# A four-layer graph network on one core: edge loads, row gathers and the node table moved within the setup, and the cell stage's one-hot to sources stored with its four cells innermost

## What was changed

The edge arrays, `dst` and `edge_weight` in the ranks' layout and `src` are loaded by 13 transfers of ScalarE's queue in the first block, the former in pieces of 112 and 15 rows in place of 127. Rows are listed before the ranks; the node product follows at once; the ranks' stage holds the store of the node table and the 49 gathers, and its two subtractions of time parts go from GpSimd to VectorE. The fields of the gathered rows are worked out after it. In the cell stage `to_src` lies as features by cells, compared with a copy of the counts laid out the same way.

```diff
+    edges = {key: sb(key + "_raw", [SLOTS, g.row_run], F32 if key == "len" else I32) for key in ("src", "dst", "len")}
+    edges["win_raw"], edges["win_time"] = sb("win_raw", [S, P * K], I32), sb("win_time", [S, P * K])
+    edges["dst_i"] = sb("dst_i", [P, S, K], I32)
+    edges["row_i"], edges["base"] = sb("row_i", [SLOTS, NW], I32), sb("base", [SLOTS, NW])
...
+def load_edge_arrays(act, g, edges):
+
+    ins, E, L = g.ins, g.E, g.row_run
+    full = E // L
+    of = {"src": ins["src"], "dst": ins["dst"], "len": ins["edge_weight1"].rearrange("n o -> (n o)")}
+    act.wait_ge(g.raw_padded, 3)
+    for key in ("dst", "src", "len"):
+        for a, b in ((0, 112), (112, full)):
+            act.dma_start(edges[key][a:b, :], of[key][a * L:b * L].rearrange("(p n) -> p n", n=L)).then_inc(g.raw_in, 16)
+        act.dma_start(edges[key][full:full + 1, 0:E - full * L], of[key][full * L:E].unsqueeze(0)).then_inc(g.raw_in, 16)
+    act.dma_start(edges["win_raw"][:], ins["dst"].rearrange("(s n) -> s n", n=P * K)).then_inc(g.win_in, 16)
+    act.dma_start(edges["win_time"][:], ins["edge_weight"].rearrange("(s n) -> s n", n=P * K)).then_inc(g.win_in, 16)
+    act.dma_start(edges["dst_i"][:], ins["dst"].rearrange("(s p k) -> p s k", p=P, k=K)).then_inc(g.win_in, 16)
+    act.dma_start(g.t["src_i"][:, 0:g.S, :], ins["src"].rearrange("(s p k) -> p s k", p=P, k=K)).then_inc(g.src_in, 16)
+
+
...
 @@ load_and_lay_out
+    edges = room()
...
+            pool.memset(t["zeros"][:], 0.0).then_inc(pool_step, 1)
+            pool.wait_ge(pool_step, 5)
...
         def _(act):
+            load_edge_arrays(act, g, edges)
             act.wait_ge(squared, 1)
...
             link = Chain(dve, chain)
+            pad_edge_arrays(dve, g, edges)
...
 @@ windows
-            sp.dma_start(raw[:], ins["dst"].rearrange("(s n) -> s n", n=L)).then_inc(loaded, 16)
-            sp.dma_start(time[:], ins["edge_weight"].rearrange("(s n) -> s n", n=L)).then_inc(loaded, 16)
-            sp.dma_start(dst_i[:], ins["dst"].rearrange("(s p k) -> p s k", p=P, k=K)).then_inc(loaded, 16)
+            for a, z in ((0, 112), (112, P)):
+                sp.dma_start(g.xa.rearrange("(p j) c -> p j c", p=P)[a:z], edges["xa"][a:z, :, :]).then_inc(g.xa_stored, 16)
             sp.wait_ge(ready, 1)
...
-            for j in range(2):
-                pool.wait_ge(rounded, j + 1)
-                pool.tensor_tensor(x, x, parts_of(j), ALU.subtract).then_inc(taken, 1)
+            for w in range(NW):
+                pool.sem_inc(tick, 1)
+                pool.indirect_dma_start(out=edges["got"][:, w, :], out_offset=None, in_=g.edge_rows[:, :],
+                                        in_offset=bass.IndirectOffsetOnAxis(ap=edges["row_i"][:, w:w + 1], axis=0))\
+                    .then_inc(g.rows_gathered, 16)
 
         @block.scalar
...
+            dve.wait_ge(rounded, 1)
+            dve.tensor_tensor(x, x, parts_of(0), ALU.subtract).then_inc(taken, 1)
...
 @@ rows_of_windows, now list_rows and fields_of_rows
-            sp.wait_ge(padded, 3)
-            for key in ("dst", "src", "len"):
-                sp.dma_start(raw[key][0:full, :], of[key][0:full * L].rearrange("(p n) -> p n", n=L)).then_inc(loaded, 16)
-                sp.dma_start(raw[key][full:full + 1, 0:tail], of[key][full * L:E].unsqueeze(0)).then_inc(loaded, 16)
...
-            pool.wait_ge(stored, 16)
-            pool.wait_ge(listed, 1)
-            for w in range(NW):
-                pool.sem_inc(tick, 1)
-                pool.indirect_dma_start(out=got[:, w, :], out_offset=None, in_=edge_rows[:, :],
-                                        in_offset=bass.IndirectOffsetOnAxis(ap=row_i[:, w:w + 1], axis=0))\
-                    .then_inc(gathered, 16)
...
 @@ attend_by_cells
-        to_src = [sb(f"to_src{b}", [SLOTS, CELLS, C], BF16) for b in two]
+        to_src = [sb(f"to_src{b}", [SLOTS, C, CELLS], BF16) for b in two]
+        source_of = sb("source_of", [SLOTS, C, CELLS], BF16)
...
-                    ins_ = pe.matmul(tally_ps[:, at * D:(at + 1) * D], to_src[r][:, i, :], to_dst[r][:, i, :], start=True, stop=True)
+                    ins_ = pe.matmul(tally_ps[:, at * D:(at + 1) * D], to_src[r][:, :, i], to_dst[r][:, i, :], start=True, stop=True)
...
-                act.copy(to_src_f[r][:, 0:len(cells(c)), :], to_src[r][:, 0:len(cells(c)), 0:P]).then_inc(to_src_out, 1)
+                act.copy(to_src_f[r][:, 0:len(cells(c)), :], to_src[r][:, 0:P, 0:len(cells(c))].rearrange("p c k -> p k c")).then_inc(to_src_out, 1)
...
-                dve.tensor_tensor(to_src[r][:, 0:m, :], rows(t["count_b"][:], m), bcast(at(0), C), ALU.is_equal)
+                dve.tensor_tensor(to_src[r][:, :, 0:m], source_of[:, :, 0:m], rows(at(0), C), ALU.is_equal)
...
+                    dve.tensor_copy(source_of[:], bcast(t["count_b"][:], CELLS)).then_inc(sources_laid, 1)
...
 @@ first_layer
-    with ExitStack() as ph:
-        xa = sb(ph, "xa_sb", [P, NB, C])
-        node_linear(g, "xa", x, [(t["Wn1_node"], t["L0_gnn_bn1"], xa)])
-        to_table(g, [(g.xa, xa)])
-    g.clear_semaphores()
...
 @@ gnn
-            room_for_cells(g, lay)
             with ExitStack() as first:
-                windows(g, first)
-                g.clear_semaphores()
-                load_edges(g, first, False)
-                g.clear_semaphores()
-                rows_of_windows(g, first)
+                with ExitStack() as early:
+                    load_and_lay_out(g, ctx, room)
+                    split_weights(g)
+                    g.clear_semaphores()
+                    list_rows(g)
+                    node_linear(g, "xa", g.t["x_sb"], [(g.t["Wn1_node"], g.t["L0_gnn_bn1"], g.edges["xa"])])
+                    g.clear_semaphores()
+                    windows(g)
+                    g.clear_semaphores()
+                    fields_of_rows(g)
                 first_layer(g, first)
                 slot_terms(g)
             g.clear_semaphores()
```

More of the change, by code:

```diff
@@ L92, in _, with room_for_edges @@
                     pool.sem_clear(s)
-def load_and_lay_out(g, ctx):
+def room_for_edges(g, keep, early):
+    nc, NB, NW, S, E, t = g.nc, g.NB, g.NW, g.S, g.E, g.t
+    KR = EDGE_ROW
+    RB = -(-E // (SLOTS * KR))
+    g.row_blocks, g.row_run = RB, RB * KR
+    sem = lambda name: g.forever.enter_context(nc.semaphore(name))
+    kept = lambda name, shape, dt=F32: keep.enter_context(g.sbuf(name, shape, dt))
+    sb = lambda name, shape, dt=F32: early.enter_context(g.sbuf(name, shape, dt))
+    g.rows_gathered, g.raw_padded, g.raw_in = sem("rows_gathered"), sem("raw_padded"), sem("raw_in")
+    g.win_in, g.src_in, g.xa_stored = sem("win_in"), sem("src_in"), sem("xa_table_stored")
+    t["src_i"], t["zeros"] = kept("src_i", [P, S + 1, K], I32), kept("zeros", [P, 26 * W])
+    t["rank_f"], t["first4"] = kept("rank_f", [P, S, K]), kept("first4", [P, S * K, 4], BF16)
+    t["iota_r"] = kept("iota_r", [P, R])
+    t["slot_len"] = kept("slot_len", [SLOTS, 3, NB, NW], BF16)
+    t["pay"], t["group"] = kept("pay", [SLOTS, NW, KR, FIELDS], BF16), kept("group", [SLOTS, NW, KR], BF16)
+    edges = {key: sb(key + "_raw", [SLOTS, g.row_run], F32 if key == "len" else I32) for key in ("src", "dst", "len")}
+    edges["win_raw"], edges["win_time"] = sb("win_raw", [S, P * K], I32), sb("win_time", [S, P * K])
+    edges["dst_i"] = sb("dst_i", [P, S, K], I32)
+    edges["row_i"], edges["base"] = sb("row_i", [SLOTS, NW], I32), sb("base", [SLOTS, NW])
+    edges["got"] = sb("edges_got", [SLOTS, NW, 3 * KR])
+    edges["xa"] = sb("xa_sb", [P, NB, C])
+    g.edges = edges
+    return edges
@@ new lines, in pad_edge_arrays @@
+def pad_edge_arrays(dve, g, edges):
+    last = slice(SLOTS - 32, SLOTS)
+    dve.memset(edges["src"][last, :], 0).then_inc(g.raw_padded, 1)
+    dve.memset(edges["dst"][last, :], 1 << 20).then_inc(g.raw_padded, 1)
+    dve.memset(edges["len"][last, :], 0.0).then_inc(g.raw_padded, 1)
+    dve.memset(g.t["src_i"][:, g.S, :], 0)
+def load_edge_arrays(act, g, edges):
[11 more added lines that the diff above has]
+    act.dma_start(g.t["src_i"][:, 0:g.S, :], ins["src"].rearrange("(s p k) -> p s k", p=P, k=K)).then_inc(g.src_in, 16)
@@ L97, in load_and_lay_out @@
+def load_and_lay_out(g, ctx, room):
     nc, ins, NB, S, N, NW = g.nc, g.ins, g.NB, g.S, g.N, g.NW
@@ L102, in sb @@
         return t
-    tensors = {}
+    tensors = t = {}
     g.t = tensors
@@ L1202, in general_gnn, with room_for_weights @@
         general_layers(g)
-def split_weights(g, ctx):
+def room_for_weights(g, ctx):
     nc, t = g.nc, g.t
@@ L1216, in split_weights @@
     be3_dram = dram("be3_dram", (3, H))
+    g.weight_drams = wt9_dram, we9_dram, be3_dram
+def split_weights(g):
+    nc, t = g.nc, g.t
+    wt9_dram, we9_dram, be3_dram = g.weight_drams
     with ExitStack() as ph:
@@ L1262, in _, with windows @@
             sp.wait_ge(consts_in, 3 * 16)
-def windows(g, ctx):
-    nc, S, ins, t = g.nc, g.S, g.ins, g.t
+def windows(g):
+    nc, S, NW, t = g.nc, g.S, g.NW, g.t
```

(89 more changed lines are left out.)

## The computation

```python
# layer 0: edge MLP with a time gate, then a sum over the edges of each node
ef = relu(edge_attr @ We1 + be1) @ We2 + be2
ef = ef * sigmoid(ts @ Wt + bt)
msg = relu(concat([x[row], ef], 1) @ Wn1 + bn1) @ Wn2 + bn2
out = segment_sum(msg, col, n) + x
# layer 1: attention of 8 heads over the edges, summed at their source
attn = einsum('ehd,ehd->eh', q[row], k[col]) / sqrt(HD)
attn = (attn + silu(len @ We1.T + be1) @ We2.T + be2) * cut
attn = exp(attn - max(attn, 0)); attn = attn / (segment_sum(attn, row, n)[row] + 1e-8)
out = segment_sum(attn[:, :, None] * v[col], row, n) @ Wo.T + bo
# layers 2 and 3: mean of neighbours, and a normalised convolution
```

## Where the time went without the edit

| what | value |
|---|---|
| median of 3 runs | 3513.57 us (3508.40 to 3518.31) |
| the profiled execution's own time | 3504.72 us |
| its span in the profile | 3503.0 us |
| TensorE, VectorE, ScalarE, GpSimd busy | 76%, 62%, 40%, 63% of the span |
| mean granted TensorE clock | 0.881 |

### Profiler output for the unedited kernel

The page is one execution under the profiler, slowest core; times in us unless marked ns, Lnnn a source line. Parts: engine busy times, 40 slices in busy tenths (PEclk is TensorE's granted clock), DMA queues, the critical chain, the costliest instruction groups (busy, mean ns, idle before and its releaser), DMA issues. The chain is left out here.

```text
span 3503.0 us, 62998 instructions
## 1 busy us (share of the span) xinstructions
PE 2664.7 (76%) x19436; PEld 1945.0 (56%) x19436; DVE 2157.7 (62%) x4031; ACT 1408.6 (40%) x2839; POOL 2210.7 (63%) x1928
## 2 busy tenths in 40 slices
PE   0002999999999999999524999999999999836490
PEld 0001555555555555555323888888888888723450
DVE  2213566666666666663361688888888888872507
ACT  1001444444444444444221565666565565520100
POOL 1041888888878878877304899999898898700000
PEclk9997899999999999988665799999999999978795
DMA  2211222222222222222104222222222221106060
GB/s 49 53 34 54 64 65 63 63 63 61 63 63 63 63 62 63 63 62 62 42 9 125 86 95 76 87 95 96 96 96 80 96 93 68 67 10 230 0 230 19
DMA packets 185462, 256.63 MB, mean 73 GB/s; under 512 B 93833, under 2 KB 148266, under 8 KB 184092
## 3 DMA queue, kind: packets, MB, share of 16 engines
q1 hardware_dynamic: 113292, 196.98, 16.9%
q0 software_dynamic: 71968, 57.04, 7.4%
HBM read 217.35 MB, written 35.66 MB: 72 GB/s over the span
## 5 line engine op out<-in xcount | busy, mean ns | idle before, releaser
L1973 POOL DMA_INDIRECT xa_got<-xa_table,xa_slot x825 | 1011.9, 1226 | 330.2 <-issue 206.7
L2433 POOL TENSOR_SCALAR from_src<-src_row,part 125x512 bf16<-125x512 bf16 (+1 forms) x325 | 484.8, 1492 | 201.1 <-DMA dst_row<-cell_rows 168.9
L2438 POOL TENSOR_SCALAR from_dst<-dst_row,half 128x512 bf16<-128x512 bf16 (+1 forms) x325 | 509.2, 1567 | 0.0
L2224 PE MATMUL sum_bank<-msg,to_src_f 128*125 128x136 f32 x2450 | 385.0, 301 | 0.0
L2275 ACT COPY q_cell<-q_ps 128x512 f32<-128x512 f32 (+1 forms) x325 | 182.5, 561 | 469.7 <-PE q_ps L2174 469.5
L2329 DVE TENSOR_TENSOR prod<-k_ps,q_cell 128x512 f32<-128x512 f32 (+1 forms) x325 | 213.9, 658 | 240.2 <-PE k_ps L2184 128.5
L2195 PE MATMUL bias_ps<-L_gnn_We_T,hid 128*128 128x8 f32 x2450 | 344.0, 266 | 0.0
L2195 PEld LDWEIGHTS bias_ps<-L_gnn_We_T,hid 128*128 128x128 f32 x2450 | 330.1, 209 | 12.2 <-issue 12.1
L1808 ACT ACTIVATE msg<-xa_got 125x384 f32<-125x384 f32 x275 | 143.7, 523 | 461.7 <-DVE xa_got L1902 461.7
L2224 PEld LDWEIGHTS sum_bank<-msg,to_src_f 128*125 128x125 f32 x2450 | 326.2, 199 | 0.0
L1896 DVE SCALAR_TENSOR_TENSOR efT<-ef_ps,L_gnn_be,gateT 128x375 f32<-128x375 f32 x275 | 166.3, 605 | 257.4 <-PE ef_ps L1711 257.3
(11 more groups left out here) (359 smaller groups left out, 4811.6 us busy)
## 6 DMA issues: line engine op xcount, KB each, us to landing
counts_in<-counts_dram SPq DMA_DIRECT2D x50, 784.0 KB, 4.7
ea<-in_edge_attr_dram SPq DMA_DIRECT2D x275, 93.8 KB
src_row<-cell_rows SPq DMA_DIRECT2D x25, 896.0 KB, 5.0
dst_row<-cell_rows SPq DMA_DIRECT2D x25, 896.0 KB, 6.8
counts_dram<-tally SPq DMA_DIRECT2D x25, 784.0 KB, 3.4
src_row<-cell_rows SPq DMA_DIRECT2D x25, 672.0 KB, 4.1
dst_row<-cell_rows SPq DMA_DIRECT2D x25, 672.0 KB, 5.5
xa_got<-xa_table,xa_slot POOLq DMA_INDIRECT x825, 3.3
```

The costliest lines, as they stand in the source:

```text
L1973: pool.indirect_dma_start(out=xa[:, k, :], out_offset=None, in_=g.xa[:, :], in_offset=bass.IndirectOffsetOnAxis(ap=xa_slot[:, k:k + 1], ax ...
L2224: ins_ = pe.matmul(sum_ps, to_src_f[r][:, i, :], msg[r][:, i, :], start=(v == 0), stop=(v == NW - 1))
L2433: pool.tensor_scalar(from_src[(b + c) % 2][:, 0:wide(c)], src_row[0:P, span(c)], t["part1"][0:P, 0:1], None, ALU.is_equal).then_inc(src_re ...
L2438: pool.tensor_scalar(from_dst[b][:, span(c)], dst_row[:, span(c)], t["half1"][:, 0:1], None, ALU.is_equal).then_inc(dst_ready, 1)
```

## Timing with the edit

The kernel now needs 5.3% less time.

| | before | after |
|---|---|---|
| median | 3515.94 us (3508.40 to 3520.78, 4 runs) | 3327.67 us (3317.96 to 3341.29, 4 runs) |
| profiled execution, its span | 3504.72, 3503.0 us | 3327.82, 3326.1 us |
| setup, to the first row gather of the first layer | 339.7 us | 210.2 us |
| from there to the first one-hot of the cell stage | 1545.9 us | 1563.4 us |
| cell stage, first one-hot to the last sum | 1204.6 us | 1143.1 us |

The ratio is 0.9469 (95% interval 0.9431 to 0.9507), 188 us less. The stages are those of the two profiled executions, which lie 177 us apart, since that of before was a quick one: setup -129.5, the first layer and what follows it +17.5, cell stage -61.5, rest -3.4.

What follows compares the result with a forecast made beforehand. Setup was taken as bound by transfers and GpSimd's issuing, the cell stage by nearly full VectorE, TensorE and GpSimd. 3513.6 - 133 (setup) - 30 (cell stage) = 3350 us, range 3310 to 3395.

Steps and rivals of the forecast that it cites:

- The setup: Up to the first layer's first row gather at 339.70 us: 17 + 64 + 58 + 14 - 20 = 133 us less.
- the cell stage's term: Cell stage: faster one-hot to sources saves 91 us of VectorE; a third, 30 us, taken because GpSimd becomes the limit.
- Loads ahead of the ranks' stage: Setup, before the ranks: early loads take away about 17 us of VectorE's 29.60 us wait.
- loads of the edge arrays: Setup, 131.87 to 197.99 us: loading `src` and the edge arrays early takes away most of it, about 64 us.
- gathers under the ranks' stage: Setup: the longer of 61 and 64 us is left in place of their sum, saving about 58 us.
- the store of the node table under it: Setup: storing the node table under the ranks' stage saves about 14 us.
- the first stage cost: Setup's first loading stage: 2.8 MB more and ScalarE's delayed square root; about 20 us given back, including slowed gathers.
- ScalarE's queue: Setup's first stage: ScalarE's square root comes behind 13 issues, part of about 20 us given back.
- The operation: Cell stage: the one-hot to sources takes about 400 ns instead of 683, 0.28 us less in each of 325 steps.
- The limit: Cell stage: GpSimd idles only 98 of 1040 us, so its builders become the limit and little more comes back.
- The forecast's way to end slower: Cell stage: TensorE's loads and ScalarE's copy read 8-byte steps; 0.5 us more per step loses 163 us, giving 3557 us.

## Looking back

### Why the prediction was right, and where it missed

The forecast was 3350 us in a range of 3310 to 3395, with 133 us less in the setup and 30 us less in the cell stage. Measured: 3515.9 to 3327.7 us, 188 us less. The side and the range held. The setup was sized well; the cell stage's term was sized at half, since the granted clock was left out of it. That the sum still came within 22 us is in part luck: in the profiles the cell stage gave 31.5 us more than forecast, and 17.5 us were lost between the setup and the cell stage, where the forecast had nothing.

**The main cause of the outcome is the setup.** With it alone the kernel took 3374.4 us against 3516.7, 142 us less; in the profiles the first row gather of the first layer moved from 339.7 to 210.2 us, 129.5 us, where 133 were forecast. Loads ahead of the ranks' stage gave 16 us (17 forecast), loads of the edge arrays 66 (64), gathers under the ranks' stage 43 (58), the store of the node table under it 14 (14), and the first stage cost 10; the forecast took 20 for that cost and for the slowing of the gathers together. Its terms:
- *Loading the edge arrays* was to give about 64 us by starting early. The 66 us are there, but 44 of them can be had without the early start. With transfers of 112 and 15 rows in place of 127, and nothing else changed, VectorE's wait for them fell from 50.8 to 6.7 us and the first gather came 44 us earlier. The forecast did not ask why 1.2 MB took 50 us. With transfers of 127 rows 0.06 of the 16 DMA engines were busy, which is one engine, at 25 GB/s; in pieces 0.72 of them, at 215 GB/s. The Trainium skill says on the page "DMA: Bandwidth & Descriptors", under "Why a DMA increments its semaphore by 16 and not by 1", that a transfer uses the largest number of engines up to 16 that divides its rows, which for 127 is one and for 112 is 16. The traces agree with that, with these shares. The early start with transfers of 127 rows was not run, so how much it would have given alone is not known.
- *The gathers under the ranks' stage* were to leave the longer of the two in place of their sum, 58 us less, with part of the 20 us given back for slowing. With the gathers put back behind the ranks the first gather of the first layer came 37 us later and the kernel took 42 us more. The ranks alone take 55 us and the 49 gathers alone 63, but together they take 81 (90.1 to 170.7). Of the 18 us over the longer, 13 are longer issues, and the rest lies at the stage's start and end: one gather's issue, 0.95 us alone, is 1.22 us in the mean beside VectorE's long operations, up to 4.5 us.
- *ScalarE's queue* did what was feared, at a small price. Its last issue blocks 36 us, and the step after the weights starts 9.7 us later than before (50.9 against 41.2): 4.6 us because the weights land later (39.4 against 34.8), and some 5 because the square root waits for that issue.

**The cell stage: the term that was mis-sized.** The forecast took 400 ns for the turned one-hot (the one-hot to sources, stored with its four cells innermost) in place of 683, GpSimd as the limit behind it, and 30 us for the kernel. With the cell stage's change alone the kernel got 54 us faster; in the profiles of the whole change the stage went from 1204.6 to 1143.1 us. The stage runs 25 groups of 49 cells, and the counts below are of the 22 whole groups between the first and the last.
- *The operation* came out slower than forecast. It takes 410 ns in one group of cells and 550 in the next by turns, and longer when it starts beside GpSimd's one-hot, so the whole stage has 545 ns at the median against 682: 0.14 us saved, not 0.28.
- *The clock, which the forecast left out,* is the step that missed. The granted clock of the stage stood at 0.94, and it was not read as a loss that could be got back. TensorE waits 0.55 us for VectorE's one-hots at one place of each group, and within 1 us of this wait's end the clock fell in 15 of 22 groups, for 3 to 17 us. After the change the wait is 0.43 us in one group and 0.30 in the next, and the clock fell in 8 of 22. The mean group gained 2.45 us, 61 us in 25 groups; 1.0 us of it, about 24 us in 25, is gained at full clock (43.9 to 42.7 and 43.4), and the other 37 us are the clock's. Filling TensorE's wait with matmuls that nobody reads, and leaving VectorE as it was, made the kernel before 66 us faster, with every group at full clock and 44.0 us.
- *The limit* was named rightly for full clock, where it was the limit before the change too. There the length of a group follows GpSimd: it is busy for 41.9 of 43.9 us before, 40.7 of 42.7 after, and 42.0 of 44.0 with the filled wait, though TensorE is busy for 0.7 us more there. GpSimd itself got faster, which the forecast did not see: its one-hot takes 2.19 us in place of 1.56 where it starts under VectorE's long one, and 43 of the 264 of full width took over 1.7 us before, 22 after. This is read from the traces; no run changed it alone. In groups with a stretch at half clock (before the change) GpSimd idles for 3.2 us and more, and TensorE for 1.9 to 2.2, about as at full clock, so there TensorE's slower work is what lengthens the group.

VectorE's time was the lever. With a fill of VectorE that gave back somewhat over half of its saved time the kernel got 34 us slower, of 61 us, and full clock was down to 4 groups of 22. The forecast's way to end slower, readers of the turned tile that slow down, was real but small: TensorE's loads of it went from 98 to 118 ns and ScalarE's copy from 598 to 642 ns at the median.

**What stays open.** The stretch from the first gather to the cell stage took 1545.9 us in the profile before, 1546 to 1547 in the two other kernels with the old setup, and 1553 to 1568 in the five with a shorter one. Part of it lies in where stretches of half clock fall at the end of the first layer: there TensorE's last steps ran at half clock in the changed kernel, and its last sums ended 13 us later behind the last gather than before. With the same setup and the old cell stage they did not. Why a shorter setup should move them was not tried. It is also open why the clock fell behind the 0.55 us wait in 15 groups and not in 7.

### What to carry to other kernels

Where the granted clock of a stage is below 1.00, cut the stage into its periods and look at which of them are longer: here the half clock behind one wait of TensorE of 0.55 us cost 2.4 us a group in the mean. Shortening the wait gave over half of that back, and filling it with matmuls that nobody reads nearly all. A transfer that takes longer than others of its size is worth a look at its number of rows and at the DMA engines' busy share before it is moved. When two stages are laid over each other, price what they share: here 55 and 63 us made 81. Where two engines hold each other up, a shorter operation of one can shorten the other's.

### What the runs showed of the hardware

**GpSimd and VectorE hold each other up in SBUF.** Before, GpSimd subtracts two SBUF tensors while VectorE starts a comparison of two SBUF tensors:

```profile
82.76 4.82 POOL L1325 TENSOR_TENSOR time_in<-time_in,time_parts 55x1875 f32<-55x1875 f32 x1 [3.54 <-ACT time_parts L1333]
83.16 6.38 DVE L1353 TENSOR_TENSOR rest<-d 55x1874 f32<-55x1874 f32 x1
```

After, the same comparison beside gathers only:

```profile
99.69 2.10 DVE L1414 TENSOR_TENSOR rest<-d 55x1874 f32<-55x1874 f32 x1
100.72 1.89 POOL L1384 DMA_INDIRECT edges_got<-edge_rows,row_i  x1 [0.30 <-issue]
```

VectorE's 6.38 us are 2.10 us of work behind the rest of GpSimd's 4.82 (82.76 + 4.82 + 2.10 is 89.7, and it ends at 89.5). The Trainium skill says on the page "SBUF — State Buffer", under "Who interferes with whom", that an instruction of VectorE with two SBUF inputs contends with one of GpSimd that reads SBUF, and it calls the contention an exclusive lock. This pair agrees. In the cell stage, where GpSimd's operation has one SBUF input, the hold is shorter than the whole instruction:

```profile
2206.62 1.57 POOL L2492 TENSOR_SCALAR from_dst<-dst_row,half 128x512 bf16<-128x512 bf16 x1
2206.90 0.69 DVE L2398 TENSOR_TENSOR to_src<-source_of,slot_ids 128x512 bf16<-128x512 bf16 x1
...
2209.84 1.57 POOL L2492 TENSOR_SCALAR from_dst<-dst_row,half 128x512 bf16<-128x512 bf16 x1
...
2210.59 0.41 DVE L2398 TENSOR_TENSOR to_src<-source_of,slot_ids 128x512 bf16<-128x512 bf16 x1
```

Started 0.28 us into GpSimd's one-hot, VectorE's takes 0.69 us; started 0.75 us into it, 0.41 us, while GpSimd still has 0.8 us to go. In the groups where it takes 0.41 alone it ends at the earliest about 0.97 us after GpSimd's start, so it is held for the first 0.55 us or so of 1.57. That is less than a lock to the end of the instruction, and the measurement decides. It goes the other way round too: where GpSimd's one-hot starts under VectorE's, it takes up to 2.19 us in place of 1.56.

**The issue of a gather is held by some of VectorE's operations and not by others.** GpSimd's issues of row gathers, 0.94 us alone, beside VectorE's operations on 55 x 1875 f32 in the ranks' stage after:

```profile
101.82 2.10 DVE L1415 TENSOR_REDUCE bad<-rest 55x1 f32<-55x1875 f32 x1
102.91 0.94 POOL L1384 DMA_INDIRECT edges_got<-edge_rows,row_i  x1 [0.30 <-issue]
...
111.12 3.32 DVE L1426 TENSOR_TENSOR win_time<-win_time,time_parts 55x1875 f32<-55x1875 f32 x1 [3.13 <-ACT time_parts L1394]
111.28 3.99 POOL L1384 DMA_INDIRECT edges_got<-edge_rows,row_i  x1 [0.30 <-issue]
```

The issue at 102.91 lies under a reduction and takes 0.94 us; that at 111.28 lies under a subtraction of two SBUF tensors and takes 3.99, ending 0.83 us after it. The longest, 4.51 us, lies under the scan.

**The same instruction at two speeds.** Where nothing holds it, the turned one-hot takes 0.41 us throughout one group and 0.55 throughout the next, by turns, and the groups at full clock take 42.7 and 43.4 us with it. What changes from group to group is the start of the row of 49 two-byte slot numbers, by 98 bytes. That this start is the reason is a reading; no run changed it alone.
